# A 96-row bias product widened to 128 rows, the first attention's rows of maxima issued from ScalarE's queue, raw values asked for earlier: a four-layer gated cross-attention model on one core

### What is the reference?

```python
# x (32, 128, 128), ctx_2048 (32, 128, 256): four layers, each a gated attention and a gated feed-forward net
x = x + tanh(g_xattn[0]) * L0_xattn(ctx, layernorm(x), b, itok)      # 16 heads of 8, keys and values from ctx
x = x + tanh(g_ffn[0])   * L0_ffn(layernorm(x), ...)                 # dense ternary net
x = x + tanh(g_xattn[1]) * L1_xattn(layernorm(x), ctx, ...)          # 16 heads of 8, ctx keys and own keys
x = x + tanh(g_ffn[1])   * L1_ffn(layernorm(x), ...)                 # causal attention, then 8 experts, top 2
x = x + tanh(g_xattn[2]) * L2_xattn(ctx, layernorm(x), mask, b)      # 8 heads of 16
x = x + tanh(g_ffn[2])   * L2_ffn(layernorm(x), ...)                 # 8 experts, top 2
x = x + tanh(g_xattn[3]) * L3_xattn(layernorm(x), ctx, lens, ...)    # depooling, no attention
x = x + tanh(g_ffn[3])   * L3_ffn(layernorm(x), ...)                 # quantized net

# the attention of layers 0 and 2, with a bias for each key:
logits = einsum('bhqd,bhkd->bhqk', Q * depth ** -0.5, K) + bias_and_mask[b, k]
out = einsum('bhqk,bhkd->bhqd', softmax(logits), V)
```

### What was edited?

Three things. (1) The bias product of layers 0 and 2 takes 128 rows instead of 96: `selbb` and `biasT` get 32 more partitions, which VectorE sets to zero once at the start; the 512 columns and the result stay. (2) For the first attention (`a0`) the two DMAs that take a sequence's maxima into the query tile are issued by ScalarE behind its own copy, instead of by SyncE; `reckon` counts 1500 ns of ScalarE for it. (3) In the attentions of layers 0, 1 and 2 the load of a pair's raw values is asked for when its queries are split (in layer 1 with its query and key product) if the buffer's previous contents have been copied by then, instead of behind the loads of keys and queries.

```diff
--- before.py
+++ after.py
@@ -26,6 +26,8 @@
 FULL = 2 * HALF // BLK
 NBLK = FULL + 8
 SPARE = 16 * ROWS
+
+BY_ACT = ("a0",)
 
 COLS = (("L0_xattn_b", 1), ("L2_b", 1), ("w1_s", 4), ("w2_s", 4), ("h1_s", 4), ("h2_s", 4), ("w3_s", 1), ("g1", 1), ("g2", 1),
         ("gamma", 1), ("beta", 1), ("g_res", 1), ("b1", 32))
@@ -111,7 +113,7 @@
         "v_copy": lambda: (("dve", 330),),
         "scores": lambda: (("pe", (230 if not s.beside else 130) + (220 if A.bias_i is not None or A.causal else 0)), ("dve", 720)),
         "max_parts": lambda: (("dve", 1050),),
-        "max_rows": lambda: (("pe", 130), ("act", 290), ("sp", 650 * A.halves)),
+        "max_rows": lambda: (("pe", 130), ("act", 1500)) if A.name in BY_ACT else (("pe", 130), ("act", 290), ("sp", 650 * A.halves)),
         "weights": lambda: (("pe", (230 if not s.scores else 130) + (220 if A.causal else 0)), ("act", 640 if A.bias_i is None else 720)),
         "sums": lambda: (("pe", 560 * len(s.blocks)),),
         "sums_copy": lambda: (("act", 620 if A.H == 16 else 400),),
@@ -353,11 +355,11 @@
         self.rows = sb("rows", [128, 2, 128])
         self.identb = sb("identb", [128, 128], BF16)
         self.cnegb = sb("cnegb", [128, 2, 128], BF16)
-        self.selbb = sb("selbb", [96, 32], BF16)
+        self.selbb = sb("selbb", [128, 32], BF16)
         self.trib = sb("trib", [128, 128], BF16)
         self.bias = sb("bias", [128, 2, 32])
         self.biasc = sb("biasc", [128, 2, 96], BF16)
-        self.biasT = sb("biasT", [96, 2, 128], BF16)
+        self.biasT = sb("biasT", [128, 2, 128], BF16)
         self.btmp = sb("btmp", [128, 32])
         self.ints = sb("ints", [128, 3, 32], I32)
         self.st = sb("st", [128, 8, 4, 6])
@@ -729,6 +731,8 @@
         do("rows_load", A=A, tile=tile, name=name, sc=sc, p=p, need=need)
         return dma(f"dma_{name}{A.at(p)}", n)
 
+    v_taken = set()
+
     def load_v(p):
         k = p % 3
         do("v_load", p=p, k=k, free=vr_free[k])
@@ -738,7 +742,13 @@
         t = inc("dve", "v_copied")
         do("v_copy", A=A, p=p, k=p % 3, need=need, free=va_free[p % 4], done=t)
         vr_free[p % 3] = t
+        v_taken.add((A.name, p))
         return t
+
+    def early_v(A, p, got):
+
+        if p < 3 or (A.name, p - 3) in v_taken:
+            got["tv"] = load_v(p)
 
     def k_split(p):
         sp_free[p % 2], k_raw[p] = split_in(("sp32", p % 2), k_raw[p])
@@ -976,6 +986,7 @@
 
             def parts():
                 xT_free[k], got["q"] = split_in(("xT", k), got["T"])
+                early_v(A, p, got)
 
             def keep():
                 got["q"] = store(got["q"], (("q", 0, 128, sc),), p)
@@ -985,7 +996,7 @@
             def loads():
                 tk = load_rows(A, "K8", "k8", "sc_k", p, (k_in[p], k8_free[A.at(p)]))
                 tq = load_rows(A, "Q8", "q8", sc, p, (got["q"], q8_free[A.at(p)]))
-                tv = load_v(p)
+                tv = got["tv"] if "tv" in got else load_v(p)
                 return {"qk": (tq, tk), "v": [], "in": tv, "copy": lambda: copy_v(A, p, tv)}
             return [n1, n2, *([lambda: k_split(p)] if first else []), qT, parts, keep, loads]
         return prep
@@ -1050,6 +1061,7 @@
             u = use(misc(), "act")
             do("x1_qk", k=k, use=u, need=(got["T"], t_w["small"]), free=(sp_free[0], sp_free[1]), q=ta)
             got["ta"], got["tb"] = ta, u.drained
+            early_v(A1, p, got)
 
         def parts():
             sp_free[0], got["q"] = split_in(("sp32", 0), got["ta"])
@@ -1786,6 +1798,12 @@
     return m.place(tile, A.at(p))[64 * half:64 * half + A.n_rows + rows_, o:o + 128]
 
 
+def max_place(m, s, half):
+
+    o = 128 * (s.b % 2)
+    return m.place(m.Q8, s.A.at(s.b // 2))[s.A.max_rows(half), :].rearrange("c (h t) -> c h t", h=8)[:, :, o:o + 128]
+
+
 def v_heads(vt, p, b2, A):
     return vt[:, p % 4, 0:2 * A.H * (A.vd + 1)].rearrange("p (b h d) -> p b h d", b=2, h=A.H)[:, b2]
 
@@ -1844,7 +1862,7 @@
         if not s.last:
             pe.wait_ge(s.bias)
         if A.bias_i is not None:
-            t = matmul(o4, m.selbb[:, s.b:s.b + 1].broadcast_to([96, 128]), m.biasT[:, A.bias_i, :].unsqueeze(1).broadcast_to([96, 4, 128]),
+            t = matmul(o4, m.selbb[:, s.b:s.b + 1].broadcast_to([128, 128]), m.biasT[:, A.bias_i, :].unsqueeze(1).broadcast_to([128, 4, 128]),
                        False, True, False)
         if A.causal:
             t = matmul(o4, m.identb[:, :], m.cnegb[:, 0, :].unsqueeze(1).broadcast_to([128, 4, 128]), False, True, False)
@@ -2128,12 +2146,15 @@
         for i in range(2):
             v.done(e.memset(m.place(m.K8, i), 1.0), ("clear_dve", i + 1))
         v.wait_ge(s.cst)
+
+        e.memset(m.biasT[96:128, :, :], 0.0)
+        e.memset(m.selbb[96:128, :], 0.0)
         e.tensor_copy(m.identb[:, :], C("ident"))
         e.tensor_copy(m.cnegb[:, 0, :], C("cneg"))
         e.tensor_copy(m.cnegb[:, 1, :], C("cnegT"))
         e.tensor_copy(m.trib[:, :], C("tri"))
         e.tensor_copy(m.onesq[:, :], C("ones"))
-        v.done(e.tensor_copy(m.selbb[:, :], C("selb")[0:96, :]), ("consts", 1))
+        v.done(e.tensor_copy(m.selbb[0:96, :], C("selb")[0:96, :]), ("consts", 1))
         v.wait_ge(s.ints)
         t = v.step(e.tensor_copy(m.btmp[:, :], m.ints[:, 0, :]))
         v.wait_ge(t)
@@ -2157,7 +2178,7 @@
             v.wait_ge(t)
             v.done(e.tensor_tensor(c3[:, 2, :], m.btmp[:, :], c3[:, 1, :], ALU.subtract), ("bias_parts", i + 1))
             v.wait_ge(u.full)
-            t = v.done(e.tensor_copy(m.biasT[:, i, :], PSB[7].bitcast(BF16)[0:96, 128 * i:128 * i + 128]), u.drained)
+            t = v.done(e.tensor_copy(m.biasT[0:96, i, :], PSB[7].bitcast(BF16)[0:96, 128 * i:128 * i + 128]), u.drained)
 
     def norm_in(s):
         v.wait_ge(s.need)
@@ -2572,6 +2593,10 @@
         n = 3 * s.A.H
         a.wait_ge(s.use.full, s.free)
         a.done(act(m.mT[0:n, s.k, :], PSB[s.use.bank].bitcast(BF16)[0:n, 0:128], ACT.Copy), s.use.drained)
+        if s.A.name in BY_ACT:
+            a.wait_ge(s.use.drained, s.rows)
+            for half in range(s.A.halves):
+                a.e.dma_start(max_place(m, s, half), m.mT[24 * half:24 * half + 24, s.k, :]).then_inc(a.sems[f"dma_m{s.k}"], 16)
 
     def weights(s):
         A = s.A
@@ -2907,16 +2932,11 @@
         load(f"v{s.k}", m.vraw[:, s.k, :].rearrange("p (b d) -> p b d", b=2), io["ctx_2048"][2 * p:2 * p + 2, :, 128:256].rearrange("b t d -> t b d"))
 
     def max_rows(s):
-        A = s.A
-        o = 128 * (s.b % 2)
+        if s.A.name in BY_ACT:
+            return
         sp.wait_ge(s.use.drained, s.rows)
-        for half in range(A.halves):
-            dst = m.place(m.Q8, A.at(s.b // 2))[A.max_rows(half), :].rearrange("c (h t) -> c h t", h=8)[:, :, o:o + 128]
-            if True:
-                load(f"m{s.k}", dst, m.mT[24 * half:24 * half + 24, s.k, :])
-            else:
-                for c in range(3):
-                    load(f"m{s.k}", dst[c:c + 1], m.mT[24 * half + 8 * c:24 * half + 8 * c + 8, s.k, :])
+        for half in range(s.A.halves):
+            load(f"m{s.k}", max_place(m, s, half), m.mT[24 * half:24 * half + 24, s.k, :])
 
     def moe1_load(s):
         sp.wait_ge(s.need)
```

### What does the profiler show before the change?

The page is one execution under the profiler, slowest core; times in us unless marked ns, Lnnn a source line. Parts: engine busy times, 40 slices in busy tenths (PEclk is TensorE's granted clock), DMA queues, the critical chain, the costliest instruction groups (busy, mean ns, idle before and its releaser), DMA issues.

```text
span 2118.7 us, 42555 instructions
## 1 busy us (share of the span) xinstructions
PE 1659.1 (78%) x14902; PEld 1075.2 (51%) x14902; DVE 1210.7 (57%) x3694; ACT 1049.7 (50%) x2179; POOL 668.7 (32%) x1156
## 2 busy tenths in 40 slices
PE   2899979999989998899779985576656677798544
PEld 0334446766656665444335664454334466686332
DVE  3656565343379887477565543454556533267657
ACT  1455443333257777355334543343334765476556
POOL 4533100200043342234532124432655340431440
PEclk9956589999979999699778998888566889898756
DMA  6645357300055653222112112354444122221100
GB/s 193 152 114 142 85 158 221 80 1 0 1 122 125 144 132 93 85 57 58 52 47 64 45 50 68 102 136 147 100 101 110 37 80 72 82 84 56 45 26 20
DMA packets 191505, 184.66 MB, mean 87 GB/s; under 512 B 26528, under 2 KB 174944, under 8 KB 189984
## 3 DMA queue, kind: packets, MB, share of 16 engines
q1 hardware_dynamic: 182288, 145.22, 25.9%
q10 hardware_dynamic: 816, 19.92, 3.1%
q0 software_dynamic: 8192, 16.79, 2.7%
HBM read 119.67 MB, written 80.74 MB: 95 GB/s over the span
## 4 chain that ended last, share of the span: by engine, by line
PE 24%; DVE 9%; issue 6%; another core or an unknown queue 6%; ACT 5%; DMA 3%; POOL 3%; SPq 2%; DVEq 1%; ACTq 0%; POOLq 0%
PE psb L1803 17%; PE psb L1815 3%; PE psb L1802 3%; SPq L2846 2%; DMA K<-tok_rows 1%; POOL tok_rows L2773 1%; DVE st L2166 1%; DMA vraw<-in_ctx 1%; DVE mneg L2209 1%; DMA KS<-tok_rows 1%; DVE X L2406 1%; ACT HB L2583 0%; DVEq L2398 0%; DVE HB L2508 0%
## 5 line engine op out<-in xcount | busy, mean ns | idle before, releaser
L2209 DVE TENSOR_REDUCE mneg<-psb 128x4 f32<-128x512 f32 (+1 forms) x576 | 382.9, 684 | 186.1 <-PE psb L1803 142.0
L2583 ACT ACTIVATE HB<-psb 128x512 f32<-128x512 f32 x384 | 218.6, 596 | 146.0 <-PE psb L1803 115.6
L1803 PE MATMUL psb<-K,Q 48*128 48x128 bf16 (+1 forms) x1280 | 186.0, 256 | 93.2 <-DVE mneg L2209 47.4
L1803 PE MATMUL psb<-Q,K 51*128 51x128 bf16 (+2 forms) x1664 | 254.8, 289 | 4.1 <-issue 2.3
L2802 POOL TENSOR_SCALAR rs<-mv 128x2 f32<-128x2 f32 (+1 forms) x88 | 19.9, 226 | 682.6 <-DVE mv L2169 681.2
L2583 ACT ACTIVATE HB<-psb,bias 128x512 f32<-128x512 f32 x192 | 130.9, 684 | 173.1 <-PE psb L1803 122.1
L1803 PEld LDWEIGHTS psb<-K,Q 48*128 48x128 bf16 (+1 forms) x1280 | 107.5, 110 | 181.5 <-issue 104.2
L1803 PEld LDWEIGHTS psb<-Q,K 51*128 51x128 bf16 (+2 forms) x1664 | 169.5, 132 | 27.6 <-issue 11.6
L1803 PE MATMUL psb<-HB,VA 128*9 128x128 f32 (+1 forms) x2560 | 156.6, 323 | 26.0 <-ACT OE L2588 18.6
L1803 PE MATMUL psb<-KS,Q 48*128 48x128 bf16 x1024 | 143.1, 233 | 14.0 <-DVE mneg L2209 13.1
L1803 PE MATMUL psb<-HB,VS 128*9 128x128 f32 (+1 forms) x2048 | 109.3, 284 | 11.6 <-issue 9.8
(11 more groups left out here) (479 smaller groups left out, 3858.4 us busy)
## 6 DMA issues: line engine op xcount, KB each, us to landing
K<-sc_k SPq DMA_DIRECT2D x96, 192.0 KB, 3.5
Q<-sc_q SPq DMA_DIRECT2D x96, 192.0 KB
tok_rows<-in_zero ACTq DMA_DIRECT2D x16, 1152.0 KB, 31.2
sc_q<-comp SPq DMA_DIRECT2D x48, 192.0 KB, 2.1
K<-tok_rows SPq DMA_DIRECT2D x72, 128.0 KB
sc_q<-comp SPq DMA_DIRECT2D x48, 128.0 KB, 2.1
vraw<-in_ctx SPq DMA_DIRECT2D x48, 128.0 KB
KS<-sc_s SPq DMA_DIRECT2D x32, 192.0 KB
```

Of the source, the lines that this page charges most:

```text
L1803: return pe.e.matmul(out, w, x, start=start, stop=stop, skip_group_check=True)
L2209: t = e.tensor_reduce(m.mneg[:, s.b % 4, s.i * A.per:(s.i + 1) * A.per], PSB[s.use.bank].rearrange("p (h k) -> p h k", h=A.per), AX.X, ALU ...
L2583: a.done(act(m.HB[:, s.slot, :], PSB[s.use.bank], ACT.Exp, bias=bz), s.use.drained)
```

### How fast was the old version?

| what | before |
|---|---|
| median of 3 runs (lowest to highest) | 2118.45 us (2103.76 to 2144.24) |
| the profiled execution, its own time | 2120.55 us |
| its span in the trace, mean granted clock | 2118.7 us, 0.836 |
| busy: PE, PEld, DVE, ACT, POOL | 1659.1, 1075.2, 1210.7, 1049.7, 668.7 us |
| bias products `psb<-biasT,selbb` | 192, 103.3 us, mean 538 ns; first at 44.0, last at 1654.8 us |
| causal mask products `psb<-cnegb,identb` | 256, 91.1 us, mean 432 ns; 861.7 to 1232.0 us |
| issues `Q<-mT` (SyncE's queue) | 224, first at 59.6, last at 1664.5 us |

### Faster or slower?

New time over old: 0.9672, so faster.

The changed kernel takes 2036.17 us (median of 10 runs, 2027.35 to 2042.01) against 2130.63 us of the kernel before on the same chip (10 runs, 2092.24 to 2144.24). The ratio is 0.9672, 95% interval 0.9627 to 0.9717. The forecast of 2081 us had the direction right and about half of the size; the median lies under the low end of its range, 2054 us. The profiled execution took 2033.51 us with a span of 2031.7 us, its mean granted clock 0.871 where it was 0.836.

A forecast was written before the change was run, and what follows sets the result against it. The prediction took TensorE, mostly at 1.2 GHz, to bound the first attention. Its terms, 42 - 10 + 2 + 3 = 37 us saved, gave 2081 us, range 2054 to 2124.

The forecast's parts named there:

- TensorE at the lower clock bounds the first attention, and the higher clock is worth 42 us there: First attention, 40 to 290 us: TensorE bounds it, mostly at 1.2 GHz; 1244 matmuls would take 98 us instead of 140.
- 8 us of loss: First attention: ScalarE's issues of maxima lose 10 us, earlier raw values gain about 2 us.
- two slow stretches: First attention, 100 to 160 and 180 to 260 us: granted clock 0.52 and 0.51, TensorE busy 57 of 60 and 77.5 of 80 us.
- Part one brings the higher clock: First attention: the 128-row bias product brings 2.4 GHz, about 7 times in 10; its 512 columns cost the same.
- Raw values asked for earlier are worth 2 us, mostly off the path: First attention: asking earlier removes some of VectorE's 15.7 us of waits, mostly off the path, about 2 us gained.
- The third attention gains 3 us, by its clock: Third attention: TensorE has gaps there, so only 3 us were allowed for its clock.
- ScalarE's issues cost a quarter of the gain, 10 us: First attention: two issues per sequence at 0.67 us each, 43 us in all, delay exponentials at the higher clock; 10 us lost.
- a sign that rows matter: Causal attention: as busy, it held 1.00 with 128-row mask products, so the 96-row bias product seemed the plainest difference.

### Why the prediction had the direction and half of the size

The main cause of the measured gain, 2130.63 to 2036.17 us, lies in two of the three parts. In the first attention the 128-row product shortened the stretches in which TensorE runs at 1.2 GHz: alone it took the stage, from its first to its last bias product, from 232.6 to 202.6 us, and all three parts took it to 188.1. In the third attention the raw values asked for earlier, with the order of work that the plan lays out from them, did it: alone they took the stage from 277.3 to 235.1 us, and all three parts to 229.9. 13.4 us came back after the third.

- *TensorE at the lower clock bounds the first attention, and the higher clock is worth 42 us there.* The bound held: a stretch of 90 us at a granted clock of 1.00 passed 273 matmuls in 20 us, where 176 to 179 had passed at 0.51. That the stage gained 44.5 us, so near to 42, is in part luck. The product alone brought 30, and the two other parts, which the forecast priced at 8 us of loss, brought the rest. The forecast also counted two slow stretches and not the one before them: up to 85 us the profile reads 1.00, but the bias products took 607 ns each. By these, 185 us of the stage were at 1.2 GHz before the change, 75 with the rows alone and 53 with all parts.
- *Part one brings the higher clock.* Half right. The 128-row product alone shortened the first attention by 30 us, to 202.6. The engine still fell to 1.2 GHz four times, but was back after 7 to 14 us, where the 96-row kernel had been as busy and stayed low for 61 and 82 us. With 96 rows and the two other parts, however, the stage took 204.7 us, nearly the same: it was at 1.2 GHz for its first 108 us and did not fall again. So there were two questions where the prediction saw one: how often the clock falls, and how soon it returns. The rows bear on the second: falls within the stage lasted 14 us at most with 128 rows, in every trace, and with 96 rows up to 82 us, though one lasted only 7. Put back to 96 rows, the changed kernel took 2064.48 us, 28 us more.
- *Raw values asked for earlier are worth 2 us, mostly off the path.* This is the step that failed. With this part alone the kernel took 2076.09 us against 2134.94 by the medians (the interval reaches past 1), and the third attention 42 us less. The 15.7 us of VectorE's waits in the first attention were read as slack of an engine with time to spare, and its 17.0 us in the third were not looked at. But score reductions stood behind the waiting copy in VectorE's order: in a run with only the rows widened, the copy waited 7.09 us and TensorE then waited 6.99 us for the reduction, with the clock at 0.54 in the 14 us that followed. A short wait thus cost its own length and the slow stretch behind it. The Trainium skill, "TensorE: Matmul & The Clock Gate", in the section "Architectural detail: the array is 16× 32×32, not 1× 128×128", says that ScalarE's and VectorE's queues are strictly first in, first out; the trace agrees, as the reductions ran only behind the copy that had waited 7.09 us.
- *The third attention gains 3 us, by its clock.* Wrong in size and in cause. It gained 47.4 us, of which 13.4 came back behind it. With the rows widened alone it stayed at 275.6 us; with raw values alone it took 235.1 us, and TensorE's idle time in it fell from 104.8 to 73.0 us. The rows add nothing clear: 237.1 us with rows and raw values. How the gain splits between the earlier arrival and the plan's changed order stays open. With the order of all other engines kept and the raw values issued late again in that stage alone, VectorE waited 28.8 us for them, more than before the change, and the stage took 245.5 us, 15.6 more; TensorE's idle time stayed at 78.7 us. Counted from the last mask product to the end, however, the late issue gave back 30.6 of the 34.0 us that the changed kernel had gained there.
- *ScalarE's issues cost a quarter of the gain, 10 us.* No such cost shows. They take 0.73 us each, near the 0.67 us counted, and leave gaps of 1.60 us in ScalarE's work; but with the maxima put back on SyncE's queue the first attention took 194.7 us, 6.6 more, where two traces of the same instructions differ by 5. There the maxima of one sequence were issued 9.3 us after their copy, and TensorE stood still for 5.14 us until they had landed, as the times suggest. The kernel took 2054.37 us, 18 us more, but the kernel before measured beside it was also 16.5 us slower; a gain in the whole is not shown.

The prediction also read the causal attention, as busy and at 1.00 with 128-row products, as a sign that rows matter; the run with rows alone agrees. The same page of the Trainium skill, Part 1, says that throttling is the default state and activity releases it. Here an engine busy 77.5 of 80 us was not released there with the 96-row product, and with 128 rows it was back within 14 us of each fall; the measurement decides. What it is in the wider product that brings the clock back, the runs do not tell: the columns are the same, and the added rows are zeros.

### What carries over to other kernels?

A wait of an engine that is not the bound is on the path when work for the bound stands behind it in that engine's order: ask what comes next in its program, not how much idle time it has. Where TensorE sits at 1.2 GHz though it is always busy, look for the stop that came just before the fall, and try filling a product that leaves part of the array's rows empty: here the filled rows alone were worth 30 us of a stage of 233, moving the raw values and the maxima 28, and all of it 44.5. Where one planning function lays out all engines' work, an earlier input also changes the order, and a run with the order held is needed to tell the two apart. Issue small inputs before the loads that wait for buffers, not behind them.

### What did the runs show of the hardware that was not expected?

- A fully busy TensorE can stay at 1.2 GHz: 77.54 of 80 us busy at a granted clock of 0.51 with a 96-row, 512-column product between 48- and 51-row pairs; with 128 rows in that product the falls within the stage lasted 3 to 14 us.
- A window of the profile that reads a granted clock of 1.00 can lie at 1.2 GHz, when it stands before the first change that the trace lists. With the product put back to 96 rows that change comes at 148.7 us, and the 55 bias products before it took 609 ns each, at a reading of 1.00, against 387 ns for those behind it. Durations of one fixed form decide.
